# A second performer and the projection behind it, in one written-out loop

**Trace summary.** The page is one execution under the profiler, slowest core; times in us unless marked ns, Lnnn a source line. Parts: engine busy times, 40 slices in busy tenths (PEclk is TensorE's granted clock), DMA queues, the critical chain, the costliest instruction groups (busy, mean ns, idle before and its releaser), DMA issues. The chain is left out here.

```text
span 2111.6 us, 35070 instructions
## 1 busy us (share of the span) xinstructions
PE 1653.1 (78%) x11159; PEld 1297.2 (61%) x11160; DVE 1096.1 (52%) x3245; ACT 744.2 (35%) x1394; POOL 732.7 (35%) x667
## 2 busy tenths in 40 slices
PE   3999999749999465886787778999089577755897
PEld 2777777538888363666376677999067333345565
DVE  2888888536766215276537541121440299952233
ACT  0577777404555111252136231111045432323010
POOL 2676666302222002232413103333110099920232
PEclk9999999769999687888879768999579799966899
DMA  3333333132332122000000345554400566626111
GB/s 67 57 74 78 77 76 64 30 99 71 88 97 55 48 85 46 1 2 13 0 1 2 100 126 166 153 161 114 92 1 1 128 157 159 152 74 157 44 47 30
DMA packets 219407, 157.99 MB, mean 75 GB/s; under 512 B 116583, under 2 KB 196404, under 8 KB 218794
## 3 DMA queue, kind: packets, MB, share of 16 engines
q1 hardware_dynamic: 203141, 138.82, 26.5%
q0 software_dynamic: 6528, 14.19, 2.3%
q10 hardware_dynamic: 9638, 3.69, 0.7%
HBM read 106.05 MB, written 32.35 MB: 66 GB/s over the span
## 5 line engine op out<-in xcount | busy, mean ns | idle before, releaser
L2211 POOL TENSOR_TENSOR ssm_scan_prod<-ssm_scan_S,ssm_crep 128x1056 f32<-128x1056 f32 x48 | 159.4, 3320 | 156.8 <-DVE ssm_scan_S L2228 156.8
L677 PE MATMUL a_psum<-a_W,a_hT 128*128 128x256 f32 (+1 forms) x640 | 149.8, 382 | 12.5 <-ACT a_hT L586 12.5
L677 PEld LDWEIGHTS a_psum<-a_W,a_hT 128*128 128x128 f32 (+1 forms) x640 | 118.5, 191 | 30.7 <-ACT a_hT L586 16.4
L1290 PE MATMUL a_psum<-a_W,a_hT 126*128 126x256 f32 x512 | 134.7, 396 | 0.0
L2252 PE MATMUL ssm_scan_psum<-ssm_ST,ssm_EW 112*128 112x512 f32 (+1 forms) x288 | 105.0, 502 | 21.8 <-PEq L1966 20.7
L2766 PE MATMUL moe_tiles_psum<-moe_tiles_XT,moe_tiles_mine 96*128 96x128 f32 x960 | 118.3, 280 | 2.1 <-DMA moe_tiles_mine<-moe_W 2.1
L2766 PEld LDWEIGHTS moe_tiles_psum<-moe_tiles_XT,moe_tiles_mine 96*128 96x128 f32 x960 | 112.7, 194 | 4.8 <-DMA moe_tiles_mine<-moe_W 2.5
L2228 DVE TENSOR_TENSOR_SCAN ssm_scan_S<-ssm_scan_X,ssm_scan_psum 128x1056 f32<-128x1056 f32 x48 | 113.0, 2354 | 4.3
L1290 PEld LDWEIGHTS a_psum<-a_W,a_hT 126*128 126x128 f32 x512 | 90.5, 192 | 30.6 <-issue 21.9
L2252 PEld LDWEIGHTS ssm_scan_psum<-ssm_ST,ssm_EW 112*128 112x128 f32 x288 | 52.0, 194 | 89.4 <-issue 68.9
L1089 POOL TENSOR_TENSOR a_rstd<-a_rstd,a_mhalf 128x8 f32<-128x8 f32 x64 | 105.1, 1642 | 5.0
(11 more groups left out here) (636 smaller groups left out, 3905.0 us busy)
## 6 DMA issues: line engine op xcount, KB each, us to landing
ssm_scan_grep<-gains SPq DMA_DIRECT2D x48, 528.0 KB, 4.6
moe_tiles_mine<-moe_W SPq DMA_DIRECT2D x40, 576.0 KB
a_X<-t SPq DMA_DIRECT2D x168, 96.0 KB
moe_route_raw<-in_L_ffn_w SPq DMA_DIRECT2D x16, 576.0 KB
t<-a_O SPq DMA_DIRECT2D x128, 64.0 KB
xrows<-in_x SPq DMA_DIRECT2D x30, 192.0 KB
a_X<-xrows SPq DMA_DIRECT2D x60, 91.9 KB
proj_X<-t SPq DMA_DIRECT2D x96, 48.0 KB
```

The costliest lines, as they stand in the source:

```text
L677: last = nc.tensor.matmul(out, hT[0:rows, kt, cols], W[0:rows, kt, :], start=(kt == 0), stop=(kt == nkt - 1))
L1290: last = nc.tensor.matmul(KQ[q][:, j, :], hT[0:MAIN, q, PARTS * j:PARTS * j + PARTS], W[0:MAIN, :], start=False, stop=True)
L2211: nc.gpsimd.tensor_tensor(prod[n % 2][:], S[n % 2][:], crep[:, cols], ALU.mult).then_inc(s_prod, 1)
```

**Timings so far.**

| what | before |
|---|---|
| time, median of 3 runs | 2123.04 us |
| the profiled execution's own time | 2113.64 us |
| span in the profile | 2111.6 us |
| TensorE matmul busy | 1653.1 us (78%) |
| VectorE busy | 1096.1 us (52%) |
| ScalarE busy | 744.2 us (35%) |
| first memset of the second performer's stage starts at | 421.54 us |
| last addition of the second performer's loop (L542) starts at | 708.43 us |
| last matmul of the projection starts at | 790.94 us |
| first matmul of the attention stage starts at | 812.42 us |

**Task.**

```python
def _performer(x, n1g, n1b, kqvw, kqvb, projw, projb, n2g, n2b, w1, b1, w2, b2, wrand):
    h = _ln(x, n1g, n1b)
    kqv = h @ kqvw + kqvb
    k, q, v = (kqv[..., :EMB], kqv[..., EMB:2 * EMB], kqv[..., 2 * EMB:])
    kp, qp = (_prm_exp(k, wrand), _prm_exp(q, wrand))
    D = jnp.einsum('btm,bm->bt', qp, jnp.sum(kp, 1))[..., None]
    kptv = jnp.einsum('btd,btm->bdm', v, kp)
    y = jnp.einsum('btm,bdm->btd', qp, kptv) / (D + 1e-08)
    y = v + (y @ projw + projb)
    h2 = _ln(y, n2g, n2b)
    return y + (jax.nn.gelu(h2 @ w1 + b1, approximate=False) @ w2 + b2)

def _forward(x, a1, a2, proj_w, proj_b):
    ...
    t = _performer(t, *a2)
    B, L, C = t.shape
    s = round(math.sqrt(L))
    t = t.transpose(0, 2, 1).reshape(B, C, s, s)
    t = _unfold(t, 3, 2, 1)
    return t @ proj_w + proj_b
```

**Modification.**

`performer` and `project` go; `tokens` does both in one loop. A class `Later` holds the second stage's weights and its first input buffers: it clears and loads them from inside the first performer's steps, prepares them on TensorE and VectorE in that performer's last steps, and issues the loads of the first two X there. In `tokens` all steps are written out, with no hardware loop. On TensorE the transposes of pair t stand between the matmuls of pair t-1, and the projection of pairs t-7 and t-8 in the same step. On SyncE a step reads back pair t-9, puts out the projected pair t-11, stores pair t-7 and loads pair t. The normalised rows, their transposes and some small tiles have two buffers each. The number of matmuls, transposes and transfers of data stays as it was; the border and the identity are made once.

```diff
+class Later:
...
+    def load_x(self, eng, i, parts):
+        for n in parts:
+            im, tl, ky = n // 6, n // 3 % 2, n % 3
+            eng.dma_start(self.X[i % 2][:, 2 * im + tl, 192 * ky:192 * ky + 192],
+                          dram(self.src, (2 * i + im) * (33 * 33 * EMB) + (16 * tl + ky) * 33 * EMB,
+                               [(2 * 33 * EMB, 8), (2 * EMB, 16), (1, 3 * EMB)])).then_inc(self.s_x[i % 2], 16)
+
...
+    def tensor(self, pe, ps, hop):
+        nc, two, three = self.nc, 2 * BANK, 3 * BANK
+        if hop == 0:
+            pe.wait_ge(self.s_w, 16 * self.LOADS)
+            for k, (_, rows) in enumerate(self.KT):
+                rows = min(rows, PARTS) if k < 4 else EMB
+                last = nc.tensor.matmul(ps[0:1, two:two + 3 * EMB], self.bcol[0:rows, k:k + 1], self.W[0:rows, k, 0:3 * EMB], start=(k == 0), stop=(k == 4))
+            nc.tensor.matmul(ps[:, two + 200:two + 201], self.w1[:], self.n2b[:, 0:1], start=True, stop=True)
+            nc.tensor.transpose(ps[:, two + 256:two + 256 + FEATS], self.wr2[:], self.ident[0:FEATS, 0:FEATS]).then_inc(self.s_raw, 1)
+        elif hop == 1:
+            pe.wait_ge(self.s_gain, 1)
+            for k, (_, rows) in enumerate(self.KT):
+                c = three + PARTS * k if k < 4 else two
+                last = nc.tensor.transpose(ps[:, c:c + rows], self.W[0:rows, k, 0:2 * EMB], self.ident[0:rows, 0:rows])
+            last.then_inc(self.s_turn, 1)
+        else:
+            pe.wait_ge(self.s_wt, 1)
+            for k, (_, rows) in enumerate(self.KT):
+                last = nc.tensor.matmul(ps[0:rows, three + 2 * FEATS * k:three + 2 * FEATS * (k + 1)], self.WT[:, k, 0:rows], self.WB[:], start=True, stop=True)
+            last.then_inc(self.s_feat, 1)
...
+                if isinstance(t, int) and 5 <= t < 8:
+                    later.load(sp, t - 5)
+                if isinstance(t, int) and t == steps:
+                    sp.wait_ge(s["border"], 32)
+                    for q in range(2):
+                        sp.wait_ge(s["out%d" % q], 16 * OUT_DMAS * 2)
+                if isinstance(t, int) and steps <= t < steps + 6:
+                    later.load_x(sp, (t - steps) // 3, range(4 * ((t - steps) % 3), 4 * ((t - steps) % 3) + 4))
...
+                if isinstance(t, int) and t == 4:
+                    later.clear(pool)
...
+                if isinstance(t, int) and steps + 2 <= t < steps + 5:
+                    later.vector(dve, ps, t - steps - 2)
...
+                if isinstance(t, int) and steps + 1 <= t < steps + 4:
+                    if t == steps + 1:
+                        pe.wait_ge(s["z0"], steps)
+                        pe.wait_ge(s["z1"], steps)
+                    later.tensor(pe, ps, t - steps - 1)
...
-def project(nc, src, dst, w, b, cls):
...
+def tokens(nc, later, dst, h0, cls):
...
+    TB = (4, 5, 0, 4, 5)
...
+                if i >= 2:
+                    sp.wait_ge(s["norm"], i - 1)
+                    later.load_x(sp, i, range(IN_DMAS))
...
+            def reload(i):
+
+                if i == 0:
+                    sp.wait_ge(s["border"], 32)
+                sp.wait_ge(s[f"out{i % 2}"], 16 * OUT_DMAS * (i // 2 + 1))
+                wait(sp, s["pt"], i - 1)
...
+            for t in range(steps + 11):
+                if live(t - 9):
+                    reload(t - 9)
+                if live(t - 11):
+                    put(t - 11)
+                if live(t - 7):
+                    store(t - 7)
+                if live(t):
+                    load(t)
...
+            for t in range(steps + 9):
+                if live(t - 4):
+                    attend(t - 4)
+                    statistics_y(t - 4)
+                    aggregate_y(t - 4)
+                if live(t - 5):
+                    finish(t - 5)
+                if live(t - 3):
+                    exponent(t - 3)
+                if live(t - 1):
+                    normalise(t - 1)
+                if live(t - 9):
+                    proj_out(t - 9)
+                if live(t - 4):
+                    normalise_y(t - 4)
+                if live(t):
+                    statistics(t)
+                if live(t - 3):
+                    keep_kp(t - 3)
+                if live(t):
+                    aggregate(t)
+                if live(t - 8):
+                    proj_tail(t - 8)
...
+            for t in range(steps + 6):
+                if live(t - 2):
+                    keep_q(t - 2)
+                if live(t - 3):
+                    keep_y(t - 3)
+                if live(t):
+                    keep(t, 0)
+                    keep(t, 1)
+                if live(t - 3):
+                    gelu(t - 3)
+                if live(t):
+                    keep(t, 3)
+                if live(t - 1):
+                    values(t - 1)
+                    squares(t - 1)
+                if live(t):
+                    keep(t, 4)
+                    keep(t, 2)
+                if live(t - 1):
+                    exponential(t - 1)
+                    keep_kv(t - 1)
+                if live(t - 6):
+                    proj_keep(t - 6)
...
+            def matmuls(i, j):
+                if j == 0:
+                    for k in range(5):
+                        pe.wait_ge(s[f"th{k}"], i + 1)
+                    wait(pe, s["z"], i)
...
+            def proj_turn(i):
+                wait(pe, s["th2"], upto(i + 7))
+                if not 0 < i + 7 <= steps:
+                    wait(pe, s["gelu"], upto(i + 4))
+                    wait(pe, s["pth"], upto(i))
+                wait(pe, s["po"], upto(i))
+                if not 0 < i <= steps:
+                    wait(pe, s["fin"], upto(i + 4))
+                    wait(pe, s["pt5"], upto(i))
+                pe.wait_ge(s[f"p_in{i % 2}"], 16 * PROJ_DMAS * (i // 2 + 1))
...
+            for t in range(steps + 8):
+                if live(t - 8):
+                    proj_matmuls(t - 8)
+                if live(t - 1):
+                    matmuls(t - 1, 0)
+                if live(t - 2):
+                    keys_values(t - 2)
+                    turn_queries(t - 2)
+                if live(t - 7):
+                    proj_turn(t - 7)
+                if live(t - 1):
+                    matmuls(t - 1, 1)
+                if live(t):
+                    turn(t, 0)
+                    turn(t, 1)
+                if live(t - 2):
+                    project_keys(t - 2)
+                if live(t - 3):
+                    turn_y(t - 3)
+                if live(t - 1):
+                    matmuls(t - 1, 2)
+                if live(t):
+                    turn(t, 3)
+                if live(t - 2):
+                    numerators(t - 2)
+                if live(t - 3):
+                    mlp1(t - 3)
+                if live(t - 1):
+                    matmuls(t - 1, 3)
+                if live(t - 3):
+                    mlp2(t - 3)
+                if live(t):
+                    turn(t, 4)
+                    turn(t, 2)
...
-    with nc.cleanup_on_exit():
-        patches(nc, "a1", a["x"], xrows, t1, under("L0_tok_a1_", performer_names))
-    with nc.cleanup_on_exit():
-        performer(nc, "a2", t1, t2, under("L0_tok_a2_", performer_names), False)
-    with nc.cleanup_on_exit():
-        project(nc, t2, h0, a["L0_tok_proj_w"], a["L0_tok_proj_b"], a["cls_tok"])
+    with nc.cleanup_on_exit(), ExitStack() as ctx:
+        later = Later(nc, ctx, t1, under("L0_tok_a2_", performer_names), a["L0_tok_proj_w"], a["L0_tok_proj_b"])
+        patches(nc, "a1", a["x"], xrows, t1, under("L0_tok_a1_", performer_names), later)
+        tokens(nc, later, t2, h0, a["cls_tok"])
```

More of the change, by code:

```diff
@@ L749, in patches @@
+def patches(nc, name, image, rows_c, dst, w, later):
     quads, tiles, steps = 2, 8, IMAGES
@@ L760, in patches @@
         ps = st.psum()
-        ident = st.sbuf("ident", [PARTS, PARTS])
+        ident = later.ident
         W = st.sbuf("W", [PARTS, COLS])
@@ L996, in patches @@
         O = [st.sbuf(f"O{p}", [PARTS, tiles, EMB]) for p in range(2)]
-        BDz = st.sbuf("BDz", [IMAGES, 33 * EMB])
+        BDz = later.BDz
         def bank(b, n=BANK):
@@ L1394 @@
 TILE, NTILE = 104, 20
-def project(nc, src, dst, w, b, cls):
-    steps, dim, taps = IMAGES // 2, 576, 9
-    ktiles = [(128 * k, 128) for k in range(4)] + [(512, 65)]
+def tokens(nc, later, dst, h0, cls):
+    tiles, steps, width = 4, IMAGES // 2, 577
+    dim, COLS = 576, 256
+    KT = later.KT
+    IN_DMAS, OUT_DMAS, PROJ_DMAS = 12, 4, 6
+    PIC = 17 * 17 * EMB
+    half = tiles // 2 * PARTS
+    TB = (4, 5, 0, 4, 5)
     with ExitStack() as ctx:
-        st = Stage(nc, ctx, "proj")
+        st = Stage(nc, ctx, "a2")
@@ L1414, in project, with pair @@
-        s_t, s_ts, s_t5, s_mm, s_o = st.sem("t"), st.sem("ts"), st.sem("t5"), st.sem("mm"), st.sem("o")
+        ident, W, PW, projw1, w1, w2, b1, b2 = later.ident, later.W, later.PW, later.projw1, later.w1, later.w2, later.b1, later.b2
```

(258 more changed lines are left out.)

808 lines of the change are left out of this document (175 added, 633 removed).

**After the run.** The edit saved 3.0% of the run time.

The changed kernel takes 2059.47 us in the median of four runs (2052.37 to 2066.72), the kernel before 2123.36 us (2117.07 to 2125.2): a ratio of 0.9704, 95% interval 0.9664 to 0.9745, or 63.9 us less.

A forecast was written before the change was run, and what follows sets the result against it. Bounds: seams with TensorE idle, and the second performer's loop, which TensorE fills. From 421.64: 6 + 12, seven steps of 14.3, nine of about 16.5, drain 45: 312 against 371.2, 59 less, or 2064 us; 2030 to 2098 eight times in ten.

The forecast's parts named there:

- the seam between the two performers: TensorE idle from 421.64 to 465.13, 43.5 us; fetching weights and two X early was to save about 25 us.
- The rival: Posed with an experiment: performer's own steps carry the gain; with projection behind the loop, below 2075 us; no chance given.
- The fill of the second performer's pipeline: From the second performer's first statistics to its first long row of matmuls: 12.2 us before, counted as 12 after.
- The price of the early preparation: The preparation's matmuls and copies stretch the first performer's drain by about 6 us.
- A step with the projection: In the second performer's loop, the projection adds about 2.2 us to TensorE's 14.3 us step: about 16.5 us, nine times.
- From the first long row to the last pair's end: Second performer's loop on TensorE: seven steps of 14.3 us and nine of about 16.5.
- The drain of the new loop: After the loop: last image's chain, its store and reading back, and six pending projections, put at 45 us.
- The strongest way to a slower kernel: SyncE's 23 transfers take 15 us a step; late reads make nine steps 24 us each, 2131 us total; slower 0.08.

**Why the prediction was right, and where its terms were off.**

The main cause of the 63.9 us is that the projection no longer has a stage of its own. With it alone put back behind the loop, the kernel took 2096.17 us against 2059.47 with it in the loop, so its place is worth 37 us by the medians and about 40 by the trace. The rest is the seam between the two performers: with the second performer's weights and first X fetched and prepared there again, the kernel took 2079.83 us, 20 us more. Together they are 2.9 of the 3.0% by the ratios to the kernel before (0.9886 and 0.9813 against 0.9704), and 62 us by the trace (40 and 22). The rival, that the new order of the performer's own operations makes its steps faster, fell: the steps were 14.28 us before the projection joins, against 14.27 in the kernel before, and with the old order of the transposes put back the time was 2053.05 us, no longer than with the new one. The written-out loop and the second buffers do not shorten a step either: with the projection put back behind the loop they stayed, and a step took 14.29 us.

- The forecast was 2064 us and the measured time is 2059.47. From the start of the second stage to the end of the projection it expected 312 us and the trace shows 305.2. That they come so close is in part luck: three terms were too low, by 7 us together, and one was 13.5 too high.
- The fill of the second performer's pipeline was put at 12 us and is 12.5.
- The price of the early preparation was put at 6 us and in the first performer's drain, the last steps in which its pipeline empties. This step missed, in size and in place. The delay at the first statistics is 10.0 us, so that the seam gave back 21 us and not 25, and nearly all of it arises at the other end: early in the first performer, SyncE stood from 71.5 to 87.4 us behind a wait for GpSimd's clears of the tiles that the weights go into. The X load behind that wait went out 12.5 us late, and VectorE waited 8.94 us for it. With nothing but the clears moved ahead of the first performer's loop, the first performer ended 8.7 us earlier and the kernel took 2048.77 us (a ratio of 0.9674 to the kernel before, against 0.9704). The drain's own price was 2.3 us in that kernel and 1.0 in the changed one. The Trainium skill (Perfetto Trace Analysis, Per-engine timelines) says that a DMA instruction waits for its semaphores in the sequencer, and that its time in the profile starts only when they are all there; the trace agrees, since the 15.9 us of this wait show as a gap ahead of the row and not as a long row.
- A step with the projection was put at 16.5 us, 2.2 more than without. This term missed too: it is 15.66, 1.38 more, since the projection's 1.79 us of matmuls stand where TensorE had waited 0.92 us for VectorE. From the first long row to the last pair's end the forecast had 248.6 us, and the trace has 235.1. Of the 13.5 us between them 6.7 are eight such steps. Another 5.3 are the last step, which the forecast counted whole though its matmuls end after 11.2 us (668.08 to 679.28), and the rest lies in the first steps.
- The drain of the new loop was put at 45 us, and behind the last pair's matmuls it is 47.5. From the end of a whole last step, as the forecast counted, it is 42. Its last four projections stand in a chain through two copies each, 6.36 us apiece, on TensorE at half its clock.
- The strongest way to a slower kernel was SyncE's 23 issues a step, with reads that come late. The issues take 14.3 us of 15.67, so there is 1.4 us to spare; in the loop TensorE stands at most 0.16 us ahead of the projection's transposes.

Why is a stage of 84 us (708.8 to 792.8) worth only some 40 when it goes? The steps with the projection pay 1.38 us each for it, 12 us together, and the drain behind the last pair's matmuls, 47.5 us, is about 30 us longer than with the projection put back behind the loop, where the performer's own drain takes 17 us.

**What to carry to other kernels.**

A stage that is paced by transfers and waits, such as this projection, can cost little in each step of a loop that another engine limits: its work fills waits that were there already, here 1.38 us a step for rows of 0.71 and 1.79 us. What is still pending when the loop ends runs alone, and cost about 30 us here. An early fetch is free only if its place in the queue waits for nothing that is late: look at what the engine that issues it would have issued next. And where a change renews the order and the staging at once, put one of them back before the order gets the credit.

**What the runs showed of the hardware that was not expected.**

The part of the program behind the projection, the same code in all kernels, took 1318.8 us in the profiled execution of before, 1333.1 after, and between 1326.4 and 1329.5 in the four experiments. That is 14 us between profiled executions of one code, more than some of the parts told apart here, so the parts were read from the trace up to the attention stage. What makes the difference stays open.

Steps that were written out issued faster than those of a hardware loop: a load took 0.63 us of SyncE's time in the written-out loop (12 in 7.61 us). In the kernel before, 24 such loads took 15.46 us in the steps that were written out, 0.64 each, and eleven took 8.85 us in the hardware loop, 0.80 each.
